# A Flamingo block with a mixture of experts: the routing table keeps token numbers alone, and the gate weights ride behind the gathered rows

## The chip, the cores and the metric

The kernel runs on 1 core of one Trainium2 chip. The metric is the device time of one execution in microseconds (us), lower is better. The times shown are medians of several executions on a chip.

## The reference

`x` is 4 x 512 tokens of width 256 (float32). The block does

```
x = x + tanh(g_xattn) * attention(layernorm(x), ctx)     # 16 heads of 64, 64 context rows a batch
x = x + tanh(g_ffn)   * moe(layernorm(x))
moe(f):  p = softmax(f @ gate_W)                          # 8 experts
         w, idx = top_k(p, 2);  w = w / sum(w)
         out = 0.5 * gelu(f @ shared_W + shared_b)
         for e: out += combine[:, e] * (gelu(f @ W1[e] + b1[e]) @ W2[e] + b2[e])
         layernorm(out) * gamma + beta
```

W1[e] is 256 x 1024 and W2[e] 1024 x 256. Each of the 2048 tokens goes to two experts, each with its own gate weight w.

## The kernel before, in words

Every engine has an instruction stream of its own, written by hand, and they meet in semaphores. Four stages follow each other:

1. Products that combine the projections with the context, up to about 75 us.
2. Attention over 16 tiles of 128 tokens (`attention_steps`). It leaves the normed rows twice: in `xn2_dram` (2048 x 256, one row a token) and transposed in `XN2T`. Under it the expert weights are loaded quarter by quarter (32 quarters of 128 x 1024, `W16`) and split into a high and a low float16 part: ScalarE writes the high part and a scaled copy (`split_high`, L290, L291), GpSimd the low part (`pool_low`, L298). `pool_lo` counts the finished quarters.
3. Routing. VectorE finds each token's two experts (L921 to L936), its place in the list sorted by expert (L957 to L965), and writes one-hots of the place: `eq_hi` says which of the 39 tiles of 128 places (L973), `OH_lo` which row in it (L982). `RH` is `eq_hi` times three factors: token number, and the gate weight as a high and a low float16 (L978 for the first choice, GpSimd's L533 for the second). TensorE multiplies `OH_lo` by `RH` (L1305, 32 products) and so has a table `tab` of 128 x 39 places: the token number and gate weight of each. Empty places have 0. VectorE turns it into `gidx` (rows to gather) and `sidx` (rows to scatter), and computes `etile`, the expert of each tile (L1011 to L1014). The last expert's four quarters (28 to 31) are split in this stage too; SP loads quarters 30 and 31 (L410) as `pool_lo` frees the two halves of `stage`. Beside this TensorE computes the shared expert's 16 tiles (`shared(t)`, L1196, L1198), ScalarE applies Gelu to them (L725), and SP stores them to `acc_rows` in four pieces (L414).
4. The mixture: 39 tiles of routed rows in 40 steps (`mixture_steps`, `mix`). Steps 0 to 3 and 36 to 39 are written out, steps 4 to 35 are a loop of 8 rounds of four. The steps overlap: in step i
   - GpSimd gathers the rows of tile i+2 (L546) into `xs`, two buffers, and scatters tile i-1 with an add into `acc_rows` (L567),
   - TensorE transposes the hidden values of tile i-1 (L1340), makes the first product of tile i (L1350), transposes the gathered rows of tile i+1 (L1319), and makes the second product of tile i-1 (L1362, L1366),
   - ScalarE does rounding of gathered rows (L717), Gelu (L743) and the high part of the hidden values (L748),
   - VectorE writes the index of tile i+2 (L999), evacuates the first product (L1036), forms the output of tile i-1 (L1046, L1050) and multiplies it by the gate weights `tab[:, 1, i-1]` (L1053), and then takes the low parts of the hidden values (L1025).

A last stage normalizes `acc_rows` and adds the residual. Every engine takes its instructions in order, so a wait holds what stands behind it. The gather of tile i+2 waited for this:

```
wait(pool, gi_ready, i + 1)      # its index column; in gather(), i is the tile gathered
wait(pool, xsT_mm, i - 1)        # the transposes of tile i - 2, which used the same buffer
```

## Time and profile before

| | |
|---|---|
| median of 3 runs | 530.38 us (529.75 to 531.59) |
| the profiled execution: its time, its span | 529.65 us, 527.9 us |
| mean granted TensorE clock over the span | 0.942 |
| busy share of the span: TensorE, VectorE, ScalarE, GpSimd | 85%, 67%, 58%, 52% |
| chain that ended last, by engine | PE 54%, DVE 20%, DMA 7%, POOL 6% |

In the profile PE is TensorE's matmuls and PEld its weight loads, DVE is VectorE, ACT ScalarE, POOL GpSimd and SP the engine that issues most transfers. L12 is line 12 of the kernel. Names with a q (DVEq) are instructions of an engine's queue, such as register work. The granted clock is 1.00 at 2.4 GHz and 0.50 at 1.2 GHz. A row of the timeline gives start, duration, engine, line, operation, output and inputs, a count, and in brackets the idle time before it with what ended it.

### The profile page before, as it was taken

How to read it: one execution, taken by the hardware profiler on the slowest of the kernel's cores; microseconds unless marked ns; L12 is line 12 of the kernel's file. 1: busy time of each engine (PE TensorE's matmuls, PEld its weight loads, DVE VectorE, ACT ScalarE, POOL GpSimd, SP SyncE). 2: the span in 40 equal slices, each digit the busy share in tenths (PEclk: the TensorE clock that was granted, in tenths of full speed). 3: DMA queues.
4: the chain of work that ended last, by engine and by line, in shares of the span. 5: the costliest groups of instructions: out<-in, count | busy, mean ns of one | idle time of the engine just before them, and what ended most of it. 6: DMA issues, size and time to landing. Idle time of an engine off the chain costs nothing.

```text
span 527.9 us, 10790 instructions
## 1 busy us (share of the span) xinstructions
PE 450.2 (85%) x2672; PEld 288.2 (55%) x2673; DVE 353.6 (67%) x808; ACT 308.1 (58%) x697; POOL 275.0 (52%) x263
## 2 busy tenths in 40 slices
PE   4898689999999985799999999999999999998000
PEld 3777257676777753546555555555555555554000
DVE  0778689989999459625666666666666666666283
ACT  1699778877788655035555555555555555555040
POOL 4455689888899848303344333333333333432163
PEclk9999999999999998579999999999999999999555
DMA  6943243333233444041222222222222222232432
GB/s 248 371 142 120 80 149 108 104 121 103 92 115 110 124 137 160 20 130 32 40 42 40 40 40 40 40 40 40 40 39 41 39 41 39 39 47 24 133 115 83
DMA packets 35261, 46.26 MB, mean 88 GB/s; under 512 B 3297, under 2 KB 30754, under 8 KB 35106
## 3 DMA queue, kind: packets, MB, share of 16 engines
q1 hardware_dynamic: 26064, 33.82, 19.6%
q0 software_dynamic: 7536, 10.36, 12.2%
q10 hardware_dynamic: 1634, 1.75, 1.1%
q8 instruction: 13, 0.21, 0.2%
q14 instruction: 14, 0.11, 0.1%
...
## 4 chain that ended last, share of the span: by engine, by line
PE 54%; DVE 20%; DMA 7%; POOL 6%; issue 6%; ACT 5%; DVEq 0%; POOLq 0%; SPq 0%; ACTq 0%
PE PS L1350 18%; PE PS L1362 13%; PE PS L1340 7%; PE PS L1366 6%; DVE mx L865 3%; DVE rsum L889 2%; DVE AT L878 2%; DMA stage<-L_ffn_W 2%; PE PS L1198 2%; POOL WE L298 2%; PE PS L1135 2%; DMA acc_rows<-AT,sslot 2%; PE PS L1319 2%; DVE AT L982 2%; POOL AT L492 1%
## 5 line engine op out<-in xcount | busy, mean ns | idle before, releaser
L743 ACT ACTIVATE AT<-PS,b1T 128x128 f32<-128x128 f32 x312 | 88.5, 366 | 93.5 <-PE PS L1340 93.5
L1025 DVE SCALAR_TENSOR_TENSOR AT<-AT 128x512 f16<-128x512 f32 x78 | 54.1, 693 | 82.7 <-ACT AT L748 82.7
L1350 PE MATMUL PS<-WE,R 128*128 x468 | 109.2, 384 | 0.0
L567 POOL DMA_INDIRECT acc_rows<-AT,sslot x39 | 62.9, 1613 | 88.5 <-DVE AT L1053 88.5
L1362 PE MATMUL PS<-WE,AT 128*128 x312 | 103.7, 379 | 3.2 <-ACT AT L748 1.8
L1366 PE MATMUL PS<-WE,AT 128*128 x312 | 85.1, 273 | 0.4 <-DVE AT L1025 0.2
L546 POOL DMA_INDIRECT AT<-xn_rows,gslot x39 | 38.7, 993 | 89.0 <-DVE gslot L999 77.6
L298 POOL TENSOR_TENSOR WE<-stage,WE 128x1024 f16<-128x1024 f32 (+1 forms) x32 | 69.6, 2180 | 19.7 <-ACT stage L291 19.3
L1350 PEld LDWEIGHTS PS<-WE,R 128*128 128x128 f16 x468 | 46.2, 99 | 48.2 <-issue 2.7
L1036 DVE COPY AT<-PS 128x512 f32<-128x512 f32 x78 | 50.0, 682 | 6.2 <-PE PS L1350 5.8
L748 ACT ACTIVATE AT<-AT 128x512 f16<-128x512 f32 x78 | 49.1, 629 | 2.5
L1362 PEld LDWEIGHTS PS<-WE,AT 128*128 128x128 f16 x312 | 30.5, 98 | 34.0 <-issue 5.0
L1340 PE MATMUL PS<-ident,AT 128*128 128x128 f32 x312 | 42.2, 278 | 2.8 <-issue 2.5
L1340 PEld LDWEIGHTS PS<-ident,AT 128*128 128x128 f32 x312 | 33.8, 141 | 14.8 <-issue 13.4
L290 ACT ACTIVATE WE<-stage 128x1024 f16<-128x1024 f32 (+1 forms) x32 | 33.8, 1058 | 7.3 <-DMA stage<-L_ffn_W 7.2
L492 POOL TENSOR_TENSOR AT<-AT,rinv 128x512 f32<-128x512 f32 x32 | 32.7, 1044 | 8.7 <-DVE rinv L893 8.2
L1263 PE MATMUL PS<-WE,AT 128*128 (+1 forms) x128 | 34.9, 273 | 0.8 <-DVE AT L878 0.8
L1217 PE MATMUL PS<-WE,BUF 128*128 128x512 f16 (+1 forms) x128 | 32.8, 378 | 3.0 <-DVE WE L809 2.1
L1264 PE MATMUL PS<-WE,AT 128*128 (+1 forms) x128 | 34.9, 273 | 0.0
L1265 PE MATMUL PS<-WE,AT 128*128 (+1 forms) x128 | 34.9, 273 | 0.0
L1366 PEld LDWEIGHTS PS<-WE,AT 128*128 128x128 f16 x312 | 30.4, 98 | 7.8 <-DVE AT L1025 1.2
L291 ACT ACTIVATE stage<-stage 128x1024 f32<-128x1024 f32 x32 | 33.7, 1052 | 0.0
...
## 6 DMA issues: line engine op xcount, KB each, us to landing
...
```

The source lines that it names most:

```text
L298: pool.tensor_tensor(at(W16[:, :, 1, :], k), stage[:, s, :], at(W16[:, :, 0, :], k), ALU.subtract).then_inc(pool_lo, 1)
L492: pool.tensor_tensor(w, w, r, ALU.mult).then_inc(p_ready, 1)
L546: pool.indirect_dma_start(xs[:, u, :], None, xn2_dram, bass.IndirectOffsetOnAxis(ap=gcol[u], axis=0)).then_inc(ga[u], 16)
L567: pool.indirect_dma_start(acc_dram, bass.IndirectOffsetOnAxis(ap=scol[s], axis=0), ys[:, s, :], None, compute_op=ALU.add).then_inc(sc[s], 16)
L743: m = act.activation(g32[:, j, :], PS[:, 2 + h, P * (j % 4):P * (j % 4 + 1)], ACT.Gelu, bias=b1T[:, bass.ds(e * HC + j, 1)], scale=1 / W_S ...
L748: act.activation(g16[:, 0, 4 * h:4 * h + 4, :].rearrange("p j n -> p (j n)"), g32[:, 4 * h:4 * h + 4, :].rearrange("p j n -> p (j n)"), AC ...
L1025: dve.scalar_tensor_tensor(g16[:, 1, part, :].rearrange("p j n -> p (j n)"), g32[:, part, :].rearrange("p j n -> p (j n)"), H_SCALE, g16[: ...
L1036: dve.tensor_copy(h32[:, BANK * h:BANK * (h + 1)], PS[:, h, :]).then_inc(h_ready, 1)
L1340: m = pe.transpose(PS[:, 2 + h, P * j:P * (j + 1)], h32[:, c0:c0 + P], ident[:, :])
L1350: m = pe.matmul(PS[:, h, :], xsT16[:, a, c, :], wp, start=(n == 0 and a == HIGH), stop=(n == 3))
L1362: pe.matmul(PS[:, 4, :].rearrange("p (a n) -> p a n", a=2), g16[:, HIGH, j, :], w, start=(j == 0), stop=False, skip_group_check=True)
L1366: m = pe.matmul(PS[:, 4, 0:D], g16[:, LOW, j, :], w[:, 0, :], start=False, stop=(j == HC - 1), skip_group_check=True)
```

## The change

- `RH` keeps the token number alone, for both choices, and VectorE makes both parts; the table's products have 39 columns instead of 117.
- The gate weights are written per token: GpSimd makes `cw`, for each token eight columns with the weight in the columns of its two experts, in five small operations. SP stores it behind each row of `xn2_dram`, which is now 264 wide. A gather brings the row and its eight weights. In each step of the mixture VectorE reads the tile's expert e and copies column D + e of the gathered rows to `w_tile` (`weights_of`), which L1079 (before: L1053) uses a step later. A gather now waits for `w_taken` as well, and `xs` lies in another place.
- GpSimd's low parts of quarters 28 and 29 move behind the one-hots. Quarters 30 and 31 move into the mixture: their high part to ScalarE at the end of steps 0 and 1, their low part to VectorE at the start of steps 1 and 2. TensorE no longer waits for all quarters ahead of the mixture, but in each step for those of its expert.
- `etile` is made ahead of the wait for the table.
- `pad_acc` is waited for earlier on GpSimd, ahead of the first write over `zero_rows`.

The diff, cut:

```
@@ -35,6 +35,7 @@
 BANK = 512
+ROW = D + EXPERTS
 QUARTERS = 4
-        assert PAIRS * P // 2 == 2048 and 2048 + PAIRS * 3 * MTILES // 2 <= 3920
+        assert PAIRS * P // 2 == 2048
         g16 = AT[:, 0:1024].bitcast(f16).rearrange("p (a j n) -> p a j n", a=2, j=HC)
@@ -115,6 +115,7 @@
                  for s in range(2)]
+        xs = BUF[:, 0:2 * ROW].rearrange("p (s n) -> p s n", s=2)
         eq_hi = BUF[:, 0:PAIRS * MTILES // 2].bitcast(f16).rearrange("p (n m) -> p n m", m=MTILES)
@@ -183,7 +185,7 @@
         cnt_ps = PS[:, 6, 256:256 + EXPERTS]
-        tab_ps = PS[:, 7, 256:256 + 3 * MTILES]
+        tab_ps = PS[:, 7, 256:256 + MTILES]
@@ -264,7 +266,9 @@
         out_t = out.rearrange("b (t p) d -> p (b t) d", p=P)
-        xn2_rows = xn2_dram.rearrange("(t p) d -> p t d", p=P)
+        xn2_rows = xn2_dram[:, 0:D].rearrange("(t p) d -> p t d", p=P)
+        cw_rows = xn2_dram[:, D:ROW].rearrange("(t p) e -> p t e", p=P)
+        cw = RT[0]
         acc_rows = acc_dram[0:TOKENS, :].rearrange("(t p) d -> p t d", p=P)
@@ -409,6 +413,10 @@
                                  ).then_inc(ld_last[q % QUARTERS], 16)
+                if k == 0:
+                    sp.wait_ge(cw_ready, 1)
+                    with nc.allow_non_contiguous_dma(reason="eight weights a token"):
+                        sp.dma_start(cw_rows, cw).then_inc(st_cw, 16)
                 tiles = slice(TPB * k, TPB * (k + 1))
@@ -523,18 +531,23 @@
+            pool.wait_ge(sinv_ready, 1)
+            pool.wait_ge(pad_acc, 16)
+            wide = [P, TILES, EXPERTS]
+            pool.tensor_scalar(wtok[:, 0, :], sm[:, 5, :], ACC_SCALE, None, ALU.mult).then_inc(wchain, 1)
+            pool.wait_ge(wchain, 1)
+            pool.tensor_tensor(wtok[:, 1, :], wtok[:, 0, :], share[:, :], ALU.mult).then_inc(wchain, 1)
+            pool.tensor_tensor(cw, RT[1], wtok[:, 0, :].unsqueeze(2).to_broadcast(wide), ALU.mult
+                               ).then_inc(wchain, 1)
+            pool.wait_ge(wchain, 2)
+            pool.tensor_tensor(cw2, RT[2], wtok[:, 1, :].unsqueeze(2).to_broadcast(wide), ALU.mult
+                               ).then_inc(wchain, 1)
+            pool.wait_ge(wchain, 4)
+            pool.tensor_tensor(cw, cw, cw2, ALU.add).then_inc(cw_ready, 1)
+            pool.wait_ge(oh_ready, PAIRS // 8)
             for v in range(2):
                 last_low(v)
-
-            pool.wait_ge(eq_ready, 1)
-            pool.wait_ge(o_mm, TILES)
-            n = slice(TILES, PAIRS)
-            for a, factor in enumerate((tokid[:, :], w16[:, 0, 1, :], w16[:, 1, 1, :])):
-                pool.tensor_tensor(RH[:, n, a, :], eq_hi[:, n, :],
-                                   factor.unsqueeze(2).to_broadcast([P, TILES, MTILES]), ALU.mult
-                                   ).then_inc(pool_oh, 1)
-            for v in range(2, QUARTERS):
-                last_low(v)
+            pool.wait_ge(st_cw, 16)
             for s in range(2):
@@ -543,13 +556,14 @@
                 alone(pool, g, pool_waits)
+                wait(pool, w_taken, i - 1)
+                alone(pool, g, pool_waits)
                 pool.indirect_dma_start(xs[:, u, :], None, xn2_dram,
...
-            pool.wait_ge(pad_acc, 16)
             for k in range(B):
@@ -707,6 +721,11 @@
+            def late_high(v):
+                act.wait_ge(ld_last[v], 16)
+                act.activation(W16[:, QUARTERS * (EXPERTS - 1) + v, 0, :], stage[:, v % 2, :], ACT.Copy, scale=W_SCALE
+                               ).then_inc(hi_done, 1)
+
             last_high(0)
@@ -724,8 +743,8 @@
                                ).then_inc(z_gelu, 1)
-                if t in (1, 5, 9):
-                    last_high(1 + t // 4)
+                if t == 1:
+                    last_high(1)
                 if t == 11:
@@ -756,6 +775,8 @@
                     hidden(1)
+                if static and i < 2:
+                    late_high(2 + i)
@@ -947,11 +968,7 @@
             link(dve.tensor_scalar(den, share[:, :], 1.0, None, ALU.add))
-            link(dve.reciprocal(sinv, den))
-            dve.tensor_scalar(wtok[:, 0, :], sinv, ACC_SCALE, None, ALU.mult)
-            link(dve.scalar_tensor_tensor(wtok[:, 1, :], share[:, :], ACC_SCALE, sinv, ALU.mult, ALU.mult))
-            link(dve.tensor_copy(w16[:, 0], wtok[:, :, :]))
-            link(dve.tensor_tensor(w16[:, 1], wtok[:, :, :], w16[:, 0], ALU.subtract))
+            dve.reciprocal(sinv, den).then_inc(sinv_ready, 1)
-            for k in (1, 0):
+            for k in range(CHOICES):
                 n = slice(TILES * k, TILES * (k + 1))
-                m = dve.tensor_tensor(eq_hi[:, n, :], iota_m[:, :].unsqueeze(1).to_broadcast(TM),
-                                      lohi[:, 1, n].unsqueeze(2).to_broadcast(TM), ALU.is_equal
-                                      ).then_inc(eq_ready, 1)
-            dve.wait_ge(eq_ready, 2)
-            for a, factor in enumerate((tokid[:, :], w16[:, 0, 0, :], w16[:, 1, 0, :])):
-                dve.tensor_tensor(RH[:, 0:TILES, a, :], eq_hi[:, 0:TILES, :], factor.unsqueeze(2).to_broadcast(TM),
-                                  ALU.mult)
+                dve.tensor_tensor(eq_hi[:, n, :], iota_m[:, :].unsqueeze(1).to_broadcast(TM),
+                                  lohi[:, 1, n].unsqueeze(2).to_broadcast(TM), ALU.is_equal).then_inc(eq_ready, 1)
+            for k in range(CHOICES):
+                n = slice(TILES * k, TILES * (k + 1))
+                dve.wait_ge(eq_ready, k + 1)
+                dve.tensor_tensor(RH[:, n, :], eq_hi[:, n, :], tokid[:, :].unsqueeze(2).to_broadcast(TM), ALU.mult)
             for n in range(0, PAIRS, 8):
@@ -1013,6 +1005,34 @@
             dve.wait_ge(etile_ready, 1)
+
+            dve.wait_ge(tab_mm, 1)
+            link(dve.tensor_copy(tab[:, 0, :], tab_ps))
+            link(dve.tensor_scalar(gidx[:, :], tab[:, 0, :], -1.0, 0.0, ALU.add, ALU.max))
+
+            def token_numbers(i, s, r):
+
+                wait(dve, ga[s], 16 * r)
+                dve.tensor_copy(gcol[s], col(gidx, i)).then_inc(gi_ready, 1)
+
+            def rows_low(i):
+
+                wait(dve, xsTh_ready, i + 1)
+                dve.tensor_tensor(xsT16[:, 1].rearrange("p c n -> p (c n)"), PS[:, 5, 0:D],
+                                  xsT16[:, 0].rearrange("p c n -> p (c n)"), ALU.subtract).then_inc(xsTl_ready, 1)
+
+            def weights_of(i, s, r, e):
+
+                wait(dve, ga[s], 16 * r)
+                dve.tensor_copy(w_tile[:, s:s + 1], xs[:, s, bass.ds(e + D, 1)]).then_inc(w_taken, 1)
+
+            token_numbers(0, 0, 0)
+            token_numbers(1, 1, 0)
+            link(dve.tensor_scalar(tab[:, 2, :], tab[:, 0, :], 0.0, None, ALU.is_equal))
+            link(dve.scalar_tensor_tensor(tab[:, 2, :], tab[:, 2, :], pad_row[:, :], tab[:, 0, :], ALU.mult,
+                                          ALU.add))
+            dve.tensor_scalar(sidx[:, :], tab[:, 2, :], -1.0, None, ALU.add).then_inc(route_ready, 1)
+            dve.wait_ge(route_ready, 1)
             rows_low(0)
...
@@ -1027,6 +1047,12 @@
+                if static and i in (1, 2):
+                    q = QUARTERS * (EXPERTS - 1) + 1 + i
+                    dve.wait_ge(hi_done, q + 1)
+                    low_written(dve, q - 1)
+                    dve.scalar_tensor_tensor(W16[:, q, 1, :], stage[:, q % 2, :], W_SCALE, W16[:, q, 0, :], ALU.mult,
+                                             ALU.subtract).then_inc(pool_lo, 1)
                 if not static or i + 2 < MTILES:
@@ -1050,8 +1076,10 @@
                     wait(dve, yb_ready, i)
-                    dve.tensor_scalar(ys[:, s, :], ys[:, s, :], col(tab[:, 1, :], i - 1), None, ALU.mult
+                    dve.tensor_scalar(ys[:, s, :], ys[:, s, :], w_tile[:, s:s + 1], None, ALU.mult
                                       ).then_inc(y_ready, 1)
+                if not static or i < MTILES:
+                    weights_of(i, u, g + 1, dve.value_load(col(etile, i), min_val=0, max_val=EXPERTS - 1))
                 if not static or i < MTILES:
@@ -1300,16 +1328,12 @@
                     pe.wait_ge(oh_ready, k // 8 + 1)
-                if k == TILES:
-                    pe.wait_ge(pool_oh, 3)
-                m = pe.matmul(tab_ps, OH_lo[:, k, :], RH[:, k, :, :].rearrange("p a m -> p (a m)"), start=(k == 0),
-                              stop=(k == PAIRS - 1))
+                m = pe.matmul(tab_ps, OH_lo[:, k, :], RH[:, k, :], start=(k == 0), stop=(k == PAIRS - 1))
             m.then_inc(tab_mm, 1)
...
             pe.wait_ge(etile_ready, 1)
-            pe.wait_ge(pool_lo, QUARTERS * EXPERTS)
@@ -1329,6 +1353,7 @@
                     e = pe.value_load(col(etile, i), min_val=0, max_val=EXPERTS - 1)
+                    wait(pe, pool_lo, e * QUARTERS + QUARTERS)
                 if static and i == 1:
@@ -1386,7 +1411,7 @@
     out = nc.dram_tensor("out", (B, S, D), f32, kind="ExternalOutput").ap()
-    xn2_dram = nc.dram_tensor("xn2_rows", (TOKENS, D), f32, kind="Internal").ap()
+    xn2_dram = nc.dram_tensor("xn2_rows", (TOKENS, ROW), f32, kind="Internal").ap()
     acc_dram = nc.dram_tensor("acc_rows", (TOKENS + P, D), f32, kind="Internal").ap()
...
     r = run_bass_kernel_spmd(nc, [arrays], core_ids=[0])
```

On VectorE, one step of the mixture's loop, from the wait for the second product (`y_mm`) on. Before (L999 is the index of the tile after next):

```order
L1046 ISA [waits sc1,y_mm]
L1046 SCALAR_TENSOR_TENSOR AT<-PS,XR 128x256
L1048 ISA
L1048 COPY sslot<-R 128x1
L1050 SCALAR_TENSOR_TENSOR AT<-PS,AT 128x256 [waits y1_ready]
L1053 ISA [waits yb_ready]
L1053 TENSOR_SCALAR AT<-AT,R 128x256
L1025 SCALAR_TENSOR_TENSOR AT<-AT 128x512 [waits gh_ready] x2
L999 ISA [waits ga1]
L999 COPY gslot<-R 128x1
```

And the same step now:

```order
L1072 ISA [waits sc1,y_mm]
L1072 SCALAR_TENSOR_TENSOR AT<-PS,XR 128x256
L1074 ISA
L1074 COPY sslot<-R 128x1
L1076 SCALAR_TENSOR_TENSOR AT<-PS,AT 128x256 [waits y1_ready]
L1079 TENSOR_SCALAR AT<-AT,w_tile 128x256 [waits yb_ready]
L1082 ISA
L1082 TENSOR_LOAD etile
L1082 ISA x2
L1027 ISA [waits ga0]
L1027 COPY w_tile<-BUF 128x1
L1045 SCALAR_TENSOR_TENSOR AT<-AT 128x512 [waits gh_ready] x2
```

The expert number's load (L1082) and the weight's copy (L1027) stand between the output and the low parts, behind the wait for `y_mm`.

On GpSimd, one step of the loop, gather and scatter. Before:

```order
L237 REGISTER_ALU [waits gi_ready]
L546 DMA AT<-xn_rows,gslot 128x256 [waits xsT_mm]
L237 REGISTER_ALU
L237 REGISTER_ALU [waits y_ready]
L567 DMA acc_rows<-AT,sslot 2176x256 [waits sc0]
```

Now:

```order
L239 REGISTER_ALU [waits gi_ready]
L561 DMA BUF<-xn_rows,gslot 128x264 [waits xsT_mm,w_taken]
L239 REGISTER_ALU
L239 REGISTER_ALU [waits y_ready]
L581 DMA acc_rows<-AT,sslot 2176x256 [waits sc0]
```

The gather has kept its place ahead of the scatter and has one more wait.

On GpSimd, from the end of attention to the first gather. Before:

```order
L521 MEMSET BUF 128x64
L298 TENSOR_TENSOR WE<-stage,WE 128x1024 [waits hi_done,scaled] x2
L533 TENSOR_TENSOR AT<-BUF,tokid 128x16x39 [waits o_mm,eq_ready]
L533 TENSOR_TENSOR AT<-BUF,w 128x16x39 x2
L298 TENSOR_TENSOR WE<-stage,WE 128x1024 [waits hi_done,scaled] x2
L546 DMA AT<-xn_rows,gslot 128x256 [waits gi_ready,st_xn2_1,st_xn2_0]
```

Now:

```order
L529 MEMSET BUF 128x64
L537 TENSOR_SCALAR wtok<-AT 128x16 [waits pad_acc,sinv_ready]
L539 TENSOR_TENSOR wtok<-wtok,share 128x16 [waits wchain]
L540 TENSOR_TENSOR BUF<-BUF,wtok 128x128
L543 TENSOR_TENSOR R<-BUF,wtok 128x128 [waits wchain]
L546 TENSOR_TENSOR BUF<-BUF,R 128x128 [waits wchain]
L302 TENSOR_TENSOR WE<-stage,WE 128x1024 [waits hi_done,scaled,oh_ready]
L302 TENSOR_TENSOR WE<-stage,WE 128x1024 [waits hi_done,scaled]
L561 DMA BUF<-xn_rows,gslot 128x264 [waits st_xn2_1,gi_ready,st_xn2_0,st_cw]
```

Two of the four splits (L298, now L302) and the three products (L533) are gone from here, the other two splits wait for the last one-hot, and the first gather waits for the store of the weights (`st_cw`).

## Rows read from the trace of the kernel before

**Rows 1.** Windows: length, busy us by engine (PE, PEld, DVE, ACT, POOL), granted clock, DMA.
```profile
192.00:196.00 4.00, 2.22 (x24) 1.29 (x22) 3.50 (x12) 1.05 (x2) 0.96 (x1) 1.00 0.39 131
207.40:231.30 23.90, 17.17 (x61) 9.88 (x62) 13.20 (x19) 2.41 (x9) 8.32 (x5) 0.50 0.21 58
240.00:480.00 240.00, 236.40 (x1392) 139.32 (x1390) 153.54 (x364) 139.99 (x405) 94.43 (x72) 1.00 0.25 39
```

**Rows 2.** Timeline of one step of the mixture's loop.
```profile
302.65 0.38 PE L1319 MATMUL PS<-ident,AT 128*128 128x128 f32 x2
...
305.14 0.99 POOL L546 DMA_INDIRECT AT<-xn_rows,gslot  x1 [1.81 <-DVE gslot L999]
...
305.79 0.42 DVE L1046 SCALAR_TENSOR_TENSOR AT<-PS,XR 128x256 f32<-128x256 f32 x1
...
306.82 0.35 DVE L1053 TENSOR_SCALAR AT<-AT,R 128x256 f32<-128x256 f32 x1
306.96 2.75 PE L1350 MATMUL PS<-WE,R 128*128 x12
...
308.02 1.59 POOL L567 DMA_INDIRECT acc_rows<-AT,sslot  x1 [1.89 <-DVE AT L1053]
308.74 0.69 DVE L1025 SCALAR_TENSOR_TENSOR AT<-AT 128x512 f16<-128x512 f32 x1 [1.56 <-ACT AT L748]
...
309.55 0.38 PE L1319 MATMUL PS<-ident,AT 128*128 128x128 f32 x2
```

**Rows 3.** Chain of waits, from routing to the gather of tile 2.
```profile
191.65 1.47 DVE BUF L922
...
197.01 0.17 DVE wtok L951
...
197.74 0.30 DVE BUF L957
...
199.36 1.89 DVE BUF L962
...
201.81 1.54 DVE BUF L973 x2
203.37 5.22 DVE AT L978 x3
208.59 8.40 DVE AT L982 x4
...
233.94 2.77 DMA AT<-xn_rows,gslot
```

**Rows 4.** Timeline of the mixture's first steps and of its last transposes.
```profile
227.68 4.55 PE L1350 MATMUL PS<-WE,R 128*128 x12
...
236.75 0.44 PE L1319 MATMUL PS<-ident,AT 128*128 128x128 f32 x2 [0.46 <-DMA AT<-xn_rows,gslot]
...
240.68 0.42 DVE L1046 SCALAR_TENSOR_TENSOR AT<-PS,XR 128x256 f32<-128x256 f32 x1 [1.83 <-PE PS L1366]
...
242.22 1.64 POOL L567 DMA_INDIRECT acc_rows<-AT,sslot  x1 [3.69 <-DVE AT L1053]
...
473.66 0.36 PEld L1319 LDWEIGHTS PS<-ident,AT 128*128 128x128 f32 x2
```

**Rows 5.** Instructions of L982: ns min/median/max, first and last start.
```profile
L982 DVE TENSOR_TENSOR AT<-BUF x4: 1211/2174/3139, 208.5 to 215.8; 128x1024 f16<-128x1024 f32 x4
```

**Rows 6.** DMA: queue (packets, MB, share of 16 engines), issue (KB, us to landing).
```profile
q0 software_dynamic: 7536, 10.36, 12.2%
...
gW<-L_ffn_gate_W ACTq DMA_DIRECT2D x1, 8.0 KB, 6.3
```

**Rows 7.** Timeline of GpSimd in routing.
```profile
199.08 2.13 POOL L298 TENSOR_TENSOR WE<-stage,WE 128x1024 f16<-128x1024 f32 x1 [6.12 <-ACT stage L291]
...
220.51 1.13 POOL L546 DMA_INDIRECT AT<-xn_rows,gslot  x1 [6.88 <-DVE gslot L999]
```

**Rows 8.** Instructions on `etile`: VectorE's load of an expert number, ns.
```profile
L1041 DVEq TENSOR_LOAD <-etile x39: 300/305/559, 237.7 to 487.1; - x39
```

30 lines of the change are left out of this document (11 added, 19 removed).

## The prediction

> **What bounds the kernel now.** The stages by windows come first [rows 1]: from 240 to 480 us TensorE is busy 236.40 of 240.00 us at a granted clock of 1.00. That is the mixture over 39 tiles of routed rows, and TensorE is its bound. Before it, from 207.4 to 231.3 us, TensorE is busy 17.17 of 23.90 us at 0.50: it waits for the routing table and then for the first gathered rows. One step of the mixture's loop is read from the timeline [rows 2]: the transposes of a tile's gathered rows (L1319) start at 302.65 and the next tile's at 309.55; between them lie the second product of the tile before (L1362, L1366), then on VectorE its output (L1046 at 305.79 to L1053, which ends at 307.17), then the scatter on GpSimd (308.02). The gather for the tile that is transposed at 309.55 was issued before all this, at 305.14. From a gather's issue to the transposes that had waited for it went 2.81 us (233.94 [rows 3] to 236.75 [rows 4]); by that these rows were there at 307.95, with 1.6 us to spare. This spare time is what the change touches.
>
> **The table.** The chain of waits [rows 3] goes through VectorE. Terms, after minus before:
> - L922 takes 1.47 us where an operation of its size takes 0.30 (L957); it lasts until GpSimd's weight split ends. That split moves behind the one-hots: -1.17.
> - L951 to L954 go to GpSimd: from 197.01 to 197.74, -0.73.
> - L962 takes 1.89 where L951 takes 0.17: again beside a split that moves away, -1.7. GpSimd's five small weight operations come at that place instead and may hold one VectorE operation or two, each up to about 0.3: +0.4.
> - L978, three products in 5.22 us, become two. Their price without GpSimd beside them isn't in the trace; between L973's 0.77 and the present 1.74 each, I take 0.8, since L973 has the same 624 elements and ran with little beside it: -3.6.
> - L982, four one-hots in 8.40 us: the shortest took 1.21 [rows 5], the others ran beside splits: 4.84, -3.56.
>
> So the one-hots end about 10.4 us earlier, at 206.6. The table's 32 products shrink from 117 to 39 columns, and `etile` is made while they run; I count nothing for both, because the gather isn't released by them any more. It now also waits for (a) two splits on GpSimd, 2.13 each [rows 7], behind the last one-hot (211), and (b) the store of the gate weights. SP issues that store only behind the load of quarter 30, which waits for the first split: about 209.5. It is 2048 pieces of 32 bytes. Its price isn't in the trace. Low end: hidden under the second split. High end: 128 pieces for each of 16 engines at the mean packet of the software queue (12.2% of 16 x 527.9 us over 7536 packets, 0.137 us) [rows 6], 17.5 us. Nearest by size of piece is `gW`, 256 pieces of 32 bytes, 6.3 us to landing [rows 6], which I take: 215.8, and 0.9 for GpSimd to start (it took 0.85 from 307.17 to 308.02 [rows 2]). First gather at 216.7 where it was at 220.51 [rows 7]: **-3.8 us** (-9 to +10). The Trainium skill, "DMA: Bandwidth & Descriptors", section Specifications, says that transfers under 512 bytes are done as a read-modify-write; that speaks for the upper half. From the first gather on the chain is as before: transposes, the last shared tile, the store of its rows, gather of tile 2 [rows 3].
>
> The rest at nothing: quarters 30 and 31 are split in steps 0 to 2 of the mixture (ScalarE one operation, VectorE one of twice L1025's size, about 1.3, each), under the waits found below; without that cover it would be up to 2.6. TensorE's per-step wait on `pool_lo` (its queue is far ahead while it waits) and SP's accumulator stores, now behind the first split (the gather of tile 2 waits for the last of them, which waits for the last shared tile anyway), cost nothing. Rows of 1056 instead of 1024 bytes: under 0.1 a gather.
>
> **The mixture.** A gather of tile i+2 must now wait for `w_taken`, because the weight of tile i sits in the row buffer that it overwrites. VectorE takes that weight in step i behind L1053 of tile i-1, so behind the second product of tile i-1. The gather leaves its early place (305.14) for one behind the output, and the transposes of tile i+2 stand on TensorE ahead of the second product of tile i. That closes a loop, once a step:
> - Transposes to the next output. In the step where TensorE had waited for a gather (236.75) the output began at 240.68: 3.93 [rows 4], against 3.14 in a step without such a wait [rows 2]. TensorE's queue loads the expert number (about 0.3, plus register work) only once the wait is over. I take 3.93, since the wait will be there in each step.
> - Output to GpSimd's start: 305.79 to 308.02, 2.23 in the loop [rows 2]; 240.68 to 242.22, 1.54 in written-out steps [rows 4].
> - The weight's copy: TENSOR_LOAD 0.305 [rows 8], register work of nearly as much (my estimate), a copy of 0.17 (as L951) and gaps, less the 0.35 of L1053 under which the queue works: 0.42.
> - Gather issue to transposes: 233.94 to 236.75, 2.81 [rows 3, 4].
>
> Sum: 9.39 in the loop, 8.70 written out. The wait binds for tiles 3 to 38: 32 in the loop, 4 outside: 32 x 9.39 + 4 x 8.70 = 335.3 us from the transposes of tile 2 to those of tile 38. Now it is 236.9 (236.75 to 473.66 [rows 4]). **+98.4 us.** TensorE will idle about 2 to 3 us a step; what is late next is only the scatter, by a gather's issue of about 1 us, and its semaphore is asked two steps on.
>
> Here the skill has a rule against the change. First the row: the scatter, issued in the same place on GpSimd, ran over the start of VectorE's L1025 (308.74) and took 1.59 [rows 2], and 1.64 at 242.22 [rows 4]: nothing as long as L1025 shows in either. The Trainium skill, "SBUF — State Buffer", section "SBUF: two separate sides", says that GpSimd can't write a DMA's descriptors while VectorE holds the shared port pair. By that each gather could wait for up to one L1025 (0.69): 36 x 0.69, 25 us more, about 649. I go by the row.
>
> **Sum.** The profiled execution took 529.65 us (span 527.9), 0.1% under the median of 530.38. 529.65 - 3.8 + 98.4 = 624.3; I say **625 us**. Loop steps of 8.7 to 10.3 (GpSimd's start 0.6 sooner, or a landing and copy 0.9 longer) and the table's ends give **600 to 655**.
>
> **Rivals.**
> 1. The wait costs a part only: TensorE restarts at once (3.14) and GpSimd starts as fast in the loop as in written-out steps (1.54). Step 3.14 + 1.54 + 0.42 + 2.81 = 7.91 in all 36: 285, +48, **574 us**. For it: each was seen somewhere. Against: the step with a wait shows 3.93, and the loop step 2.23. Chance 0.08.
> 2. The wait is covered and only the table counts: **526 us**, down to 521, faster. It decides whether the gather is issued 2.81 before 309.55, by 306.74. L1053, which stands ahead of the copy, ends at 307.17, and copy and start follow. For it: the spare 1.6 us, and VectorE could take the weight early if its queue allowed it. Against: the queue is in order. Chance 0.04.
> 3. TensorE's clock falls to 1.2 GHz in the mixture. At 0.50 [rows 1] the 12 products of L1350 took 4.55 us (227.68 [rows 4]) against 2.75 at the full clock (306.96 [rows 2]), 1.65 times. The 3.14 us from transposes to output become 5.2, a step 11.4: 36 steps 412 us, +175, **700 us**. Against: TensorE kept 1.00 while busy 2.22 of 4.00 us [rows 1], and it would be busy two thirds of each step. Chance 0.05. The Trainium skill, "TensorE: Matmul & The Clock Gate", section "What's actually happening", says that the throttled state is the default and activity releases it; idle time in each of 36 steps is what could bring it back.
> 4. The small store takes its high end, 17.5 us: the first gather comes at 230, +9.5 instead of -3.8, **638 us**. Inside the range. Chance 0.08.
>
> **Numbers.** My forecast without rival 4 has 0.75. Range 600 to 655 holds forecast and rival 4, 0.83; outside are rivals 1 to 3. About 0.3% is what a measurement here can tell. Faster by more than that: 0.04 (rival 2). Within: 0.01. Slower: 0.95.
>
> **What would show it.** Right: in the mixture the gather's idle time released by the weight's copy on VectorE, not by `gslot`; TensorE idle before the transposes with the gather as releaser, about 1.5 to 2.5 us a step in some 36 steps; transposes 9 to 10 us apart; issue idle between transposes and second product; busy share of TensorE near two thirds at clock 1.00. In the table: L922 and L962 at 0.3 and 0.2, one-hots 1.1 to 1.2 each, gather released by the DMA of the weights. Wrong: transposes still 6.6 us apart, or a gather issued before the output; a clock of 0.50 past 240 us; a first gather later than 221.

## The result and the profile after

| | before | after |
|---|---|---|
| median (of 4 and 4 runs on one chip) | 530.28 us | 678.8 us (674.3 to 681.54) |
| ratio, 95% interval | | 1.2802 [1.2755, 1.2848] |
| profiled execution: time, span | 529.65, 527.9 us | 674.3, 672.5 us |
| mean granted clock over the span | 0.942 | 0.898 |
| transposes of tile 2, of tile 38 | 236.75, 473.88 us | 233.02, 615.29 us |

The direction was right, the size was not: 625 us was forecast (600 to 655). The span grew by 144.6 us. It divides at two starts of the transposes of gathered rows (L1343, before L1319): up to tile 2, -3.7 us; the 36 steps from tile 2 to tile 38, 382.3 instead of 237.1, +145.1; the tail, 57.2 instead of 54.0, +3.2. So all of the loss is in the step: 10.62 us, where it was 6.59 and 9.39 (8.70 in four of them) was forecast. (Ratios leave disturbed executions out, which medians don't: 5 of 13 in e8, at 535.8 to 537.4 us, and 3 of 6 in e10 below, at 529.8 to 532.4.)

Windows of the kernel after, the stretches of [rows 1]: length, then busy time of PE, PEld, DVE, ACT and POOL, granted clock, DMA share, GB/s.

```profile
207.40:231.30 23.90, 13.54 (x52) 7.03 (x51) 7.13 (x15) 5.52 (x17) 6.71 (x5) 0.79 0.66 191
240.00:480.00 240.00, 173.45 (x868) 92.73 (x868) 103.40 (x252) 86.81 (x249) 70.95 (x46) 0.89 0.16 26
```

In the mixture TensorE is busy 173 of 240 us instead of 236, and its clock is no longer 1.00 but 0.89. The table of waits, after: who waited for whom, us in total, times, longest.

```profile
POOL BUF L561 <- DVE w_tile L1027: 274.5, 37, 13.5
...
PE PS L1343 <- DMA BUF<-xn_rows,gslot: 105.3, 38, 10.1
...
DVE w_tile L1027 <- issue: 19.4, 39, 0.8
```

This is the forecast's loop: the gather (L561) waits for the weight's copy (L1027), and TensorE for the gather. The timeline of two steps of the loop, after. L1343 transposes the gathered rows, L1387 is the second product, L1072 to L1079 the output, L1045 the low part of the hidden values.

```profile
340.87 0.69 PE L1343 MATMUL PS<-ident,BUF 128*128 128x128 f32 x2 [2.50 <-DMA BUF<-xn_rows,gslot]
...
341.77 0.61 PE L1387 MATMUL PS<-WE,AT 128*128 x1 [0.21 <-issue]
...
344.26 0.38 PE L1387 MATMUL PS<-WE,AT 128*128 x1
...
345.88 0.42 DVE L1072 SCALAR_TENSOR_TENSOR AT<-PS,XR 128x256 f32<-128x256 f32 x1 [3.36 <-PE PS L1391]
...
348.21 0.69 DVE L1045 SCALAR_TENSOR_TENSOR AT<-AT 128x512 f16<-128x512 f32 x1 [0.42 <-ACT AT L767]
348.61 1.16 POOL L561 DMA_INDIRECT BUF<-xn_rows,gslot  x1 [7.37 <-DVE w_tile L1027]
...
349.90 0.69 DVE L1045 SCALAR_TENSOR_TENSOR AT<-AT 128x512 f16<-128x512 f32 x1 [1.00 <-ACT AT L767]
...
350.08 1.98 POOL L581 DMA_INDIRECT acc_rows<-AT,sslot  x1 [0.30 <-issue]
...
351.64 0.44 PE L1343 MATMUL PS<-ident,BUF 128*128 128x128 f32 x2 [2.44 <-DMA BUF<-xn_rows,gslot]
...
355.62 0.42 DVE L1072 SCALAR_TENSOR_TENSOR AT<-PS,XR 128x256 f32<-128x256 f32 x1 [2.58 <-PE PS L1391]
...
356.54 0.35 DVE L1079 TENSOR_SCALAR AT<-AT,w_tile 128x256 f32<-128x256 f32 x1
...
357.39 0.15 DVE L1027 COPY w_tile<-BUF 128x1 f32 x1 [0.50 <-issue]
...
357.87 0.69 DVE L1045 SCALAR_TENSOR_TENSOR AT<-AT 128x512 f16<-128x512 f32 x1 [0.32 <-ACT AT L767]
358.37 1.05 POOL L561 DMA_INDIRECT BUF<-xn_rows,gslot  x1 [6.31 <-DVE w_tile L1027]
...
361.38 0.69 PE L1343 MATMUL PS<-ident,BUF 128*128 128x128 f32 x2 [2.54 <-DMA BUF<-xn_rows,gslot]
```

Read the second step (351.64 to 361.38, 9.74 us) against the forecast's terms: transposes to output 3.98 (3.93 forecast); output to the end of the weight's copy 1.27 + 0.65; to GpSimd's start 0.83 (together 2.75; 2.23 + 0.42 forecast); gather to transposes 3.01 (2.81). The first step (340.87 to 351.64, 10.77 us) has another reason: its products take 0.61 to 0.64 us each up to 344.26, and 0.38 after it, so transposes to output last 5.01. That is TensorE at 1.2 GHz after 2.50 us idle, and again at 2.4 GHz later in the same step. Steps near 9.75 and near 10.7 us alternate in the middle of the mixture; the first ten take 9.3 to 12.2, the last four 11.4 to 13.0.

The timeline of routing, after:

```profile
198.71 1.53 DVE L990 TENSOR_TENSOR BUF<-iota_m,BUF 128x624 f16<-128x624 f32 x2
200.16 1.52 DVE L995 TENSOR_TENSOR AT<-BUF,tokid 128x624 f16<-128x624 f16 x2
201.59 4.62 DVE L998 TENSOR_TENSOR AT<-BUF 128x1024 f16<-128x1024 f32 x4
...
206.30 4.37 POOL L302 TENSOR_TENSOR WE<-stage,WE 128x1024 f16<-128x1024 f32 x2 [8.19 <-DVE AT L998]
...
209.04 0.51 SPq L419 DMA_DIRECT2D xn_rows<-BUF  x1
...
213.92 1.13 POOL L561 DMA_INDIRECT BUF<-xn_rows,gslot  x1 [3.25 <-DMA xn_rows<-BUF]
...
220.14 0.66 PE L1343 MATMUL PS<-ident,BUF 128*128 128x128 f32 x2 [10.12 <-DMA BUF<-xn_rows,gslot]
```

The one-hots end at 206.2 (206.6 forecast), and the small store is on its way from 209.04 to 213.6 (4.6 us where 6.3 was taken). So the first gather goes out at 213.92, 6.6 us earlier than before and not 3.8. But its rows are used only at 220.14, 6.2 us later, where before it took 3.6 (220.51 [rows 7] to 224.10, the line below): SP had meanwhile issued the load of quarter 31 and 0.5 MB stores of `acc_rows`, and the chip moves 191 GB/s in this stretch (58 before [rows 1]). Tile 2 has -3.7 in the end, by two misses that cancel. The transposes of tile 0, before:

```profile
224.10 0.63 PE L1319 MATMUL PS<-ident,AT 128*128 128x128 f32 x2
```

### The profile page after: what moved, and what is told of

Same layout as the page of the kernel before. It is cut to its first block, busy times and chain, and to the rows that moved or that the text cites. A ratio compares the mean times of both kernels' runs of the same rounds, so it can differ in the third digit from the quotient of the medians.

```text
span 672.5 us, 11034 instructions
## 1 busy us (share of the span) xinstructions
PE 489.9 (73%) x2672; PEld 295.8 (44%) x2673; DVE 358.0 (53%) x843; ACT 306.3 (46%) x695; POOL 284.0 (42%) x263
## 4 chain that ended last, share of the span: by engine, by line
PE 31%; DMA 22%; DVE 18%; issue 15%; POOL 5%; ACT 4%; DVEq 4%; POOLq 1%; SPq 0%; ACTq 0%
DMA BUF<-xn_rows,gslot 18%; PE PS L1387 14%; PE PS L1391 7%; PE PS L1343 3%; DVEq L1082 3%; DVE AT L1076 2%; DVE mx L886 2%; DVE rsum L910 2%; DVE AT L899 2%; POOL WE L302 2%; PE PS L1163 1%; POOL AT L500 1%; PE PS L1226 1%; DMA stage<-L_ffn_W 1%; DMA WE<-L_xattn_Wk 1%
## 5 line engine op out<-in xcount | busy, mean ns | idle before, releaser
L561 POOL DMA_INDIRECT BUF<-xn_rows,gslot x39 | 43.8, 1123 | 278.1 <-DVE w_tile L1027 274.5
L1387 PE MATMUL PS<-WE,AT 128*128 x312 | 135.3, 465 | 16.6 <-issue 14.8
L1391 PE MATMUL PS<-WE,AT 128*128 x312 | 99.3, 318 | 0.1
L1343 PE MATMUL PS<-ident,BUF 128*128 128x128 f32 x78 | 21.6, 370 | 105.3 <-DMA BUF<-xn_rows,gslot 105.3
L581 POOL DMA_INDIRECT acc_rows<-AT,sslot x39 | 76.1, 1952 | 28.6 <-DVE AT L1079 17.6
L1045 DVE SCALAR_TENSOR_TENSOR AT<-AT 128x512 f16<-128x512 f32 x78 | 54.0, 692 | 54.0 <-ACT AT L767 53.9
L1072 DVE SCALAR_TENSOR_TENSOR AT<-PS,XR 128x256 f32<-128x256 f32 x39 | 16.5, 424 | 121.4 <-PE PS L1391 121.4
L302 POOL TENSOR_TENSOR WE<-stage,WE 128x1024 f16<-128x1024 f32 (+1 forms) x30 | 63.9, 2135 | 19.5 <-ACT stage L295 10.9
L1387 PEld LDWEIGHTS PS<-WE,AT 128*128 128x128 f16 x312 | 35.5, 114 | 76.5 <-issue 56.9
L736 ACT ACTIVATE R<-PS 128x256 f16<-128x256 f32 x39 | 14.9, 383 | 108.3 <-PE PS L1343 108.3
L1343 PEld LDWEIGHTS PS<-ident,BUF 128*128 128x128 f32 x78 | 9.5, 170 | 124.0 <-DMA BUF<-xn_rows,gslot 63.7
L1021 DVE TENSOR_TENSOR R<-PS,R 128x256 f16<-128x256 f32 x39 | 16.5, 424 | 45.1 <-ACT R L736 45.1
L1391 PEld LDWEIGHTS PS<-WE,AT 128*128 128x128 f16 x312 | 35.6, 114 | 8.9 <-DVE AT L1045 1.2
L1291 PE MATMUL PS<-WE,AT 128*128 (+1 forms) x128 | 34.9, 273 | 0.8 <-DVE AT L899 0.8
```

The source lines that it names most:

```text
L302: pool.tensor_tensor(at(W16[:, :, 1, :], k), stage[:, s, :], at(W16[:, :, 0, :], k), ALU.subtract).then_inc(pool_lo, 1)
L561: pool.indirect_dma_start(xs[:, u, :], None, xn2_dram, bass.IndirectOffsetOnAxis(ap=gcol[u], axis=0)).then_inc(ga[u], 16)
L581: pool.indirect_dma_start(acc_dram, bass.IndirectOffsetOnAxis(ap=scol[s], axis=0), ys[:, s, :], None, compute_op=ALU.add).then_inc(sc[s], 16)
L1045: dve.scalar_tensor_tensor(g16[:, 1, part, :].rearrange("p j n -> p (j n)"), g32[:, part, :].rearrange("p j n -> p (j n)"), H_SCALE, g16[: ...
L1343: m = pe.transpose(PS[:, 5, P * c:P * (c + 1)], xs[:, u, P * c:P * (c + 1)], ident[:, :])
L1387: pe.matmul(PS[:, 4, :].rearrange("p (a n) -> p a n", a=2), g16[:, HIGH, j, :], w, start=(j == 0), stop=False, skip_group_check=True)
```

## The experiments

All times are against the kernel before on the same chip. "36 steps" goes from the transposes of tile 2 to those of tile 38 in the profiled execution.

| kernel | median us | ratio, 95% | tile 2 at | 36 steps | one step | mean clock |
|---|---|---|---|---|---|---|
| e2 late wait alone | 666.58 | 1.256 [1.249, 1.264] | 237.32 | 371.6 | 10.32 | 0.873 |
| e3 number ahead | 666.47 | 1.259 [1.250, 1.268] | 236.73 | 372.3 | 10.34 | 0.881 |
| e4 filler | 648.48 | 1.227 [1.219, 1.235] | 235.59 | 351.5 | 9.76 | 0.959 |
| e12 late wait, filler | 624.74 | 1.175 [1.171, 1.180] | 240.31 | 329.4 | 9.15 | 0.940 |
| e5 take early | 537.57 | 1.017 [1.014, 1.020] | 232.50 | 248.3 | 6.90 | 0.951 |
| e6 splits back | 536.28 | 1.015 [1.011, 1.020] | 231.95 | 244.9 | 6.80 | 0.934 |
| e7 store ahead | 533.86 | 1.011 [1.008, 1.014] | 230.56 | 246.6 | 6.85 | 0.950 |
| e8 splits behind gathers | 528.62 | 0.998 [0.995, 1.001] | | | | |
| e9 take between | 529.96 | 1.000 [0.998, 1.002] | 233.44 | 240.5 | 6.68 | 0.947 |
| e10 all moved | 526.83 | 0.984 [0.980, 0.988] | 224.14 | 240.6 | 6.68 | 0.953 |
| e11 before, extra load | 533.13 | 1.004 [1.002, 1.007] | 237.41 | 240.9 | 6.69 | 0.928 |
| e13 before, load and waits | 535.29 | 1.011 [1.009, 1.013] | 237.36 | 242.9 | 6.75 | 0.932 |

**The wait alone.** To the kernel before:

```diff
                 wait(pool, xsT_mm, i - 1)
                 alone(pool, g, pool_waits)
+                wait(pool, y_ready, i - 2)
+                alone(pool, g, pool_waits)
                 pool.indirect_dma_start(xs[:, u, :], None, xn2_dram,
```

> The kernel before, with one wait added: the gather of tile i+2 also waits for y_ready of tile i-1, on which nothing of it depends. Wait theory: this wait alone makes most of the loss. A step is 3.98 from transposes to output, 1.38 output, 0.85 GpSimd's start, 2.8 to 3.0 gather: 9.0 to 9.2 at the full clock, up to 10 with stretches at half clock; 36 steps, so 530 + 36 x (2.5 to 3.4): 620 to 652 us. The rest up to 678.8 would be the weight's copy and the expert number behind it (0.65 a step) and its share of the clock. Rival (the wait is covered, something else in the change costs): 530 to 545 us.

666.6 us, above the range: one wait, with no weight copied, no table changed and no row widened, makes 136 of the 148 us. So the loss is the wait's. But the mechanism lacked a term.

**The number ahead.** In the changed kernel VectorE loads the number for the weight ahead of the output's wait, not behind the output:

```diff
                 if not static or i + 1 < MTILES:
                     rows_low(i + 1)
+                if not static or i < MTILES:
+                    own = dve.value_load(col(etile, i), min_val=0, max_val=EXPERTS - 1)
...
-                    weights_of(i, u, g + 1, dve.value_load(col(etile, i), min_val=0, max_val=EXPERTS - 1))
+                    weights_of(i, u, g + 1, own)
```

> The changed kernel, the load of tile i's expert number moved ahead of the output of tile i-1 on VectorE, the weight's copy left behind it. The copy should then start at once behind L1079: 0.50 us less on the loop in each of 36 steps, 18 us, and a little more if the shorter stall lets TensorE keep its clock: 645 to 662 us. If the load were hidden already, no difference from 678.8.

12 us came off, less than expected. The load did cost what was expected, but most of that was lost again where the clock acts. On the mean of the 36 steps, the way from the end of the output to the gather's start takes 0.88 us where the changed kernel takes 1.47: 0.59 less a step, 21 us. But transposes to output take 5.18 us instead of 4.74, and the granted clock from 240 to 480 us is 0.87 instead of 0.89. GpSimd's rows of the kernel after, and then of e3, by line: operation, count, busy us, mean ns, idle before.

```profile
L581 POOL DMA_INDIRECT acc_rows<-AT,sslot x39 | 76.1, 1952 | 28.6 <-DVE AT L1079 17.6 <-issue 11.0
L561 POOL DMA_INDIRECT BUF<-xn_rows,gslot x39 | 43.8, 1123 | 278.1 <-DVE w_tile L1027 274.5 <-DMA xn_rows<-BUF 3.3 <-issue 0.3
```

```profile
L581 POOL DMA_INDIRECT acc_rows<-AT,sslot x39 | 62.3, 1598 | 27.5 <-DVE AT L1081 16.5 <-issue 11.0
L561 POOL DMA_INDIRECT BUF<-xn_rows,gslot x39 | 39.4, 1009 | 287.2 <-DVE w_tile L1027 283.5 <-DMA xn_rows<-BUF 3.4 <-issue 0.3
```

A step of e3, VectorE and GpSimd:

```profile
344.38 0.99 POOL L561 DMA_INDIRECT BUF<-xn_rows,gslot  x1 [6.00 <-DVE w_tile L1027]
344.57 0.69 DVE L1045 SCALAR_TENSOR_TENSOR AT<-AT 128x512 f16<-128x512 f32 x1 [1.00 <-ACT AT L767]
...
345.68 1.59 POOL L581 DMA_INDIRECT acc_rows<-AT,sslot  x1 [0.30 <-issue]
```

Here the gather starts ahead of VectorE's L1045 and the scatter between two of them; they take 0.99 and 1.59 us, though L1045 runs beside the rest of the gather. In the changed kernel they start while L1045 runs. The gather at 358.37 finds 0.19 us of it left and takes 1.05, the one at 348.61 finds 0.29 left and takes 1.16, the scatter at 350.08 finds 0.51 left and takes 1.98. So each takes longer by what is left of L1045, less 0.13. The Trainium skill, "SBUF — State Buffer", section "SBUF: two separate sides", has it that one of VectorE and GpSimd holds the shared port pair for its whole instruction and that GpSimd can't write a DMA's descriptors meanwhile; these rows agree. The price is 0.11 us on the mean gather and 0.35 on the mean scatter, not the 0.69 of a whole L1045, because the issues come late in it.

**The clock.** In the changed kernel, ahead of the transposes, so where TensorE waits for rows:

```diff
                 if not static or i + 1 < MTILES:
+                    for n in range(FILL):        # FILL = 7, written to a bank that nothing uses
+                        pe.matmul(PS[:, 7, :], xsT16[:, HIGH, 0, :], W16e[:, 0, 0, HIGH, 0:BANK], start=True, stop=True)
                     transpose_rows(g + (u + 1) // 2, 1 - u)
```

> The changed kernel, with 7 extra products of 128x128 by 128x512 on TensorE in each step, written to an unused bank, ahead of the transposes that wait for the gather. They leave no result. They take 7 x 0.22 = 1.5 us at the full clock, inside the 2.4 us for which TensorE is idle there. Clock theory (stretches at half clock, brought by that idle time, are worth 10.62 - 9.75 = 0.87 us a step): the clock stays at 1.00 and the steps are all about 9.75 us: 36 x 0.87 = 31 us less, 640 to 655 us. Rival (the long steps have another cause, such as the gather meeting VectorE's operations): no faster than 674.

Seven useless products a step make the kernel 30 us faster. The steps of the loop take 9.5 to 9.9 us now (the last four 10.3 to 10.8), and the granted clock from 240 to 480 us is 1.00. The gain lies where TensorE works: on the mean of the 36 steps, transposes to output take 3.91 us instead of 4.74, and none of the other three terms changes by more than 0.03. The mean step of 9.76 is close to the 9.74 of the full-clock step read above. So the miss of 1.23 us a step (10.62 against 9.39) divides into 0.86 for the clock and 0.37 for terms that I took too small.

**The wait, at full clock.** The same seven products in e2:

> The kernel before with the gathers' wait for the output of the tile before (666.6 us), and seven filler products 128x512 a step on TensorE, which nothing uses, where it waits for the gathered rows. Theory (the loop's period is the wait's chain at full clock, and half clock adds 0.8 to 0.9 us a step to it): the same 25 to 32 us come off as came off the changed kernel: 634 to 642 us. Rival (the clock is a thing of the changed kernel alone, or the fillers' gain there was another one): 660 to 672 us.

More came off than expected, 42 us. Here too it came off between transposes and output, 3.97 us a step instead of 5.12. A step of its loop, timeline of e12 (L1357 are the fillers, L1048 and L1055 the output, L548 the gather):

```profile
375.16 0.44 PE L1321 MATMUL PS<-ident,AT 128*128 128x128 f32 x2
...
379.18 0.42 DVE L1048 SCALAR_TENSOR_TENSOR AT<-PS,XR 128x256 f32<-128x256 f32 x1 [2.46 <-PE PS L1370]
...
380.21 0.35 DVE L1055 TENSOR_SCALAR AT<-AT,R 128x256 f32<-128x256 f32 x1
...
381.39 0.99 POOL L548 DMA_INDIRECT AT<-xn_rows,gslot  x1 [6.07 <-DVE AT L1055]
...
382.23 1.67 PE L1357 MATMUL PS<-WE,R 128*128 128x512 f16 x7
...
384.31 0.43 PE L1321 MATMUL PS<-ident,AT 128*128 128x128 f32 x2 [0.41 <-DMA AT<-xn_rows,gslot]
```

4.02 + 2.21 + 2.92 = 9.15, where the forecast had 3.93 + 2.23 + 2.81 = 8.97 for the wait without a weight. Against e4's 9.76 the weight's load, its copy and the slower gather cost 0.61 a step (0.42 taken).

**The weight taken early.** If the wait is the loss, taking the weight ahead of everything else in its step must give it back. The wait for `y_ready` has to come with it: without it the copy could overwrite a weight that L1079 hasn't used yet, and such a version (e1) is not correct and has no time. In the changed kernel:

```diff
+                if not static or i < MTILES:
+                    wait(dve, y_ready, i - 1)
+                    weights_of(i, u, g + 1, dve.value_load(col(etile, i), min_val=0, max_val=EXPERTS - 1))
                 if not static or i + 2 < MTILES:
                     token_numbers(i + 2, u, g + 1)
...
-                if not static or i < MTILES:
-                    weights_of(i, u, g + 1, dve.value_load(col(etile, i), min_val=0, max_val=EXPERTS - 1))
```

> The changed kernel with one thing moved: VectorE takes tile i's weight at the start of step i (behind a wait for y_ready of tile i-2, long there), ahead of the index column of tile i+2, and no longer behind the output of tile i-1. Wait theory: the gather goes back to its early place, the transposes are 6.6 us apart again, TensorE's clock stays at 1.00 in the mixture, and what is left is the table's gain of 3.7 us as the changed kernel's trace shows it: 524 to 528 us. Rival (longer rows, the changed gather or TensorE's wait on pool_lo cost by themselves): the mixture stays above 7.5 us a step, 560 us or more.

141 of the 148 us are gone, and the clock is at 1.00 from 240 to 460 us with no filler. But it is 9 us slower than before, not 2 to 6 faster. Tile 2 keeps its gain of 4.2 us; the step takes 6.90 instead of 6.59. Three kernels looked for this in the front first. To e5, in e6, GpSimd splits quarter 28 ahead of the small operations and 29 to 31 behind the one-hots, with the high parts under the shared expert and none in the mixture:

```diff
+            last_low(0)
...
-            for v in range(2):
+            for v in range(1, QUARTERS):
...
-                if t == 1:
-                    last_high(1)
+                if t in (1, 5, 9):
+                    last_high(1 + t // 4)
...
-                if static and i < 2:
-                    late_high(2 + i)
...
```

> As e5_take_early, and the last expert's splits back in their old places on ScalarE and GpSimd (none in the mixture, none held until the last one-hot). Theory (the smaller table carries the gain, the moved splits only shift it): VectorE's L943, L979 and two one-hots are held by GpSimd again, about 6.5 us more, but the first gather no longer stands behind two splits of 4.4 us and the weights' store leaves early: the first gather at 213 to 216 against 213.9, 524 to 529 us. Rival (the moved splits carry the gain): 530 us or more.

With no split left in the mixture nothing sure changed: 1.3 us less, inside the spread. The late splits do slow the step from tile 3 to tile 4 (7.43 us in e5, 7.29 in e7, 6.28 in e6 and before). By the profiled executions the 36 steps of e5 are 3.4 us longer than those of e6, but those of e7, which has the same late splits, only 1.7.

To e5, in e7, SP issues the small store first, and GpSimd waits for the accumulator stores behind the gathers of tiles 2 and 3:

```diff
+            sp.wait_ge(cw_ready, 1)
+            with nc.allow_non_contiguous_dma(reason="eight weights a token"):
+                sp.dma_start(cw_rows, cw).then_inc(st_cw, 16)
...
-            for k in range(B):
-                pool.wait_ge(st_acc[k], 16)
...
+                if static and i == 1:
+                    for k in range(B):
+                        pool.wait_ge(st_acc[k], 16)
```

> As e5_take_early, with the store of the gate weights ahead of the load of quarter 30 on SP, and GpSimd's wait for the accumulator's stores behind the gathers of tiles 2 and 3. The small store (4.6 us to landing in the changed kernel's trace) then ends near 203, the first gather goes when the splits end (210.7 + 0.5) instead of 213.9, and the gather of tile 2 isn't held by the last accumulator store: 3 to 5 us less than e5_take_early, 520 to 523 us. If the small store was hidden behind the rest of the start: within 1 us of e5_take_early.

This gave 3.7 us, less than expected. To e7, in e8:

```diff
-            pool.wait_ge(oh_ready, PAIRS // 8)
-            for v in range(2):
-                last_low(v)
...
             gather(0, 1)
+            for v in range(2):
+                last_low(v)
```

> As e7_store_ahead, with the two splits of GpSimd behind the gathers of tiles 0 and 1. VectorE's small operations behind the one-hots are no longer held (two of them took 1.5 and 1.8 us), the first gather goes at about 209, and its rows don't meet the backlog of SP's transfers, which now waits for the splits: 2 to 4 us less than e7_store_ahead, 517 to 521 us. If the start is bound by the last shared tile and its store instead: no difference from e7_store_ahead.

It gave about 5 more by the medians, 7 by the ratios; the time expected, 517 to 521 us, was not reached (its own profiled execution lies 7 us above its median, so I don't read places in it). All three leave the step alone, and with it the cause.

**Where the take stands.** The timeline of VectorE in a step of e5 (L1065 is the copy of h, L1366 TensorE's transposes of it):

```profile
339.32 0.15 DVE L1027 COPY w_tile<-BUF 128x1 f32 x1 [0.72 <-issue]
...
339.68 1.29 DVE L1065 COPY AT<-PS 128x512 f32<-128x512 f32 x2
...
340.50 1.25 PE L1366 MATMUL PS<-ident,AT 128*128 128x128 f32 x8 [0.49 <-DVE AT L1065]
```

The number's load and the copy stand ahead of the copies of h, and TensorE comes too early for those. The rows of these transposes, before and then in e5, by line: busy us, mean ns, idle before.

```profile
L1340 PE MATMUL PS<-ident,AT 128*128 128x128 f32 x312 | 42.2, 278 | 2.8 <-issue 2.5
L1366 PE MATMUL PS<-ident,AT 128*128 128x128 f32 x312 | 44.7, 280 | 8.0 <-DVE AT L1065 6.4 <-DVE WE L1054 0.8 <-issue 0.5
```

TensorE's idle time there is 8.0 us, 6.4 of it released by that copy, where it was 2.8. So the take went into the gap in which VectorE waits for ScalarE between its two low parts, and takes the weight of the next tile there (that of tile 0 is taken ahead of the mixture):

```diff
                     hidden_low(0)
+                    if not static or i + 1 < MTILES:
+                        wait(dve, y_ready, i)
+                        weights_of(i + 1, 1 - u, g + 1 + u, dve.value_load(col(etile, i + 1), min_val=0, max_val=EXPERTS - 1))
                     hidden_low(1)
```

> The kernel with the weight taken early (537.6 us), but the weight of tile i+1 is taken in step i between VectorE's two low parts of g, where it stands idle 0.9 to 1.0 us for ScalarE, instead of at the start of step i+1 ahead of the copies of h. Theory (the 7 us over the kernel before come from the number load and the copy, 0.3 to 0.5 us a step ahead of the copies of h on VectorE, for which TensorE's transposes of h wait, so that the step takes 6.9 us instead of 6.57): the step goes back to 6.5 to 6.65 us, 36 of them give back 9 to 12 us, 526 to 530 us. Rival (VectorE or TensorE has too much per step wherever the take stands, or the loss is in the front and the tail): 534 to 538 us.

7.6 us back, the step is at 6.68 (6.5 to 6.65 expected), the time at that of the kernel before. Timeline of VectorE in e9, with TensorE's next transposes of h (L1367):

```profile
353.10 0.69 DVE L1046 SCALAR_TENSOR_TENSOR AT<-AT 128x512 f16<-128x512 f32 x1 [1.36 <-ACT AT L767]
353.95 0.15 DVE L1027 COPY w_tile<-BUF 128x1 f32 x1 [0.16 <-issue]
354.80 0.69 DVE L1046 SCALAR_TENSOR_TENSOR AT<-AT 128x512 f16<-128x512 f32 x1 [0.69 <-ACT AT L767]
...
357.40 1.09 PE L1367 MATMUL PS<-ident,AT 128*128 128x128 f32 x8 [0.51 <-issue]
```

The copy lies in the gap, and the second low part still waits 0.69 us for ScalarE after it: on VectorE the take is hidden. The step isn't quite back, though. Over the 24 steps from tile 10 to tile 34, far from the late splits, it is 6.66 us on the mean, against 6.57 before and 6.82 in e5. What makes this last 0.1 us a step isn't shown. One candidate is TensorE, whose queue now also waits for `pool_lo` in each step, just ahead of the transposes of h. Its idle time there, released by nothing that the profile shows, is 0.51 us in the last row (0.47 to 0.54 in the steps of the loop that show it), and in a row of the kernel before it is 0.41 (0.36 to 0.41):

```profile
358.57 1.09 PE L1340 MATMUL PS<-ident,AT 128*128 128x128 f32 x8 [0.41 <-issue]
```

No run has that wait alone.

**All of it.** e8 with the take between:

> The version with the table alone, the small store ahead of load 30, two splits behind the first gathers (528.6 us), with the take between the two low parts of g as well. Theory: what the take gives back in the loop (9 to 12 us) adds to what the front already gained: 516 to 521 us, 2% under the kernel before. Rival (take not the cause): 527 to 530 us.

By the ratio this is the version that beats both, 1.6% under the kernel before (1.2 to 2.0%), where 2% was expected. The median of all six executions, 526.8 us, is only 0.6% under it and misses the 516 to 521 expected. GpSimd and TensorE at its first gathers, timeline of e10 (L557 is the gather):

```profile
209.40 1.13 POOL L557 DMA_INDIRECT BUF<-xn_rows,gslot  x1 [10.80 <-DVE gslot L1014]
210.84 0.95 POOL L557 DMA_INDIRECT BUF<-xn_rows,gslot  x1 [0.30 <-issue]
211.81 4.20 POOL L302 TENSOR_TENSOR WE<-stage,WE 128x1024 f16<-128x1024 f32 x2
...
212.51 0.66 PE L1343 MATMUL PS<-ident,BUF 128*128 128x128 f32 x2 [2.00 <-DMA BUF<-xn_rows,gslot]
```

The gather is released by its index, not by a store or a split, and goes out 11.1 us before [rows 7]; its rows are used 3.1 us later. In this profiled execution (521.37 us) tile 2 comes 12.6 us earlier, the steps give 3.5 back.

**What the early take cost.** The kernel before with an extra number load and a 128x1 copy at the step's start (e11), and with the two waits of the early take as well (e13):

```diff
+                if not static or i < MTILES:
+                    wait(dve, y_ready, i - 1)               # e13 alone
+                    x = dve.value_load(col(etile, i), min_val=0, max_val=EXPERTS - 1)
+                    wait(dve, ga[u], 16 * (g + 1))          # e13 alone
+                    dve.tensor_copy(w2[:, u:u + 1], tab[:, 1, bass.ds(x, 1)])
                 if not static or i + 2 < MTILES:
                     token_numbers(i + 2, u, g + 1)
```

> The kernel before, with nothing of the change but one more number load and one more 128x1 copy on VectorE at the start of each step, ahead of the copies of h; the copied value is used by nothing. Theory: 0.3 to 0.4 us a step, 37 steps, 539 to 545 us against 529 of before. Rival (the loss of the early take comes from the wider rows, from TensorE or from the front): 528 to 532 us.

> The kernel before with the extra number load and 128x1 copy (533.1 us), and with the two waits that the early take has beside them, for the output of the tile two before and for the gathered rows of this tile, both long over when VectorE comes to them. Theory (the rest of what the early take costs a step, 6.90 us against 6.69, is VectorE's work for two more waits on a count worked out in a register, also ahead of the copies of h): the step comes to 6.85 to 6.95 us, 537 to 542 us. Rival (the rest is in the dynamic address into the gathered rows, the wider rows, or TensorE): 531 to 535 us.

3 and 5.5 us: each is a part, neither reaches its expectation. Of the 11.2 us by which the 36 steps of e5 are longer, load and copy make 3.8 and the two waits 1.9. Between 1.7 and 3.4 can be the late splits (e7 and e5 against e6). What makes the other 2 to 4 us stays open. TensorE's wait on `pool_lo` in each step is a candidate that was not tried; the copy's source at an address from a register was not tried by itself, since in the kernel before it would read rows that a gather overwrites.

## Why the prediction was right and wrong

- **The table, -3.8 us: -3.7, by two misses.** L990 at 0.8, L995 at 0.8, the one-hots and the splits came as written. The small store took 4.6 us instead of 6.3, and GpSimd started 0.3 us behind it and not 0.9, so the first gather came 2.8 us before the forecast's 216.7. The forecast took the chain behind the first gather to be as before; but its rows took 6.2 us to their use instead of 3.6, behind transfers that SP had started meanwhile, to which the forecast gave nothing. That -3.7 met -3.8 is luck. Rival 4 (the high end of the store) was wrong, and by its own terms, 209.5 + 17.5 + 0.9, its first gather would come at 227.9, not at 230.
- **The mechanism of the mixture: right.** The gather is released by the weight's copy, TensorE idles 2.3 to 3.3 us a step before the transposes, with the gather as releaser, and issue idle stands between transposes and second product. e2 shows the wait as the cause, e5 that without it 141 us are gone.
- **Its size: wrong, the step that failed.** 32 x 9.39 + 4 x 8.70 = 335.3 us became 36 x 10.62 = 382.3. These 47 us and 3 in the tail are the whole miss of the profiled execution (674.3 us against 624.3). Two parts of it: the terms at full clock were 9.76 by e4 (weight's load, copy and gather 0.61 instead of 0.42, the wait's own chain 9.15 instead of 8.97; no written-out step was shorter): 16 us. The rest, 31 us, is the clock, and e4 took 30 off.
- **The clock stood among the rivals as all or nothing** (700 us, chance 0.05), against it the argument that TensorE kept 1.00 while busy 2.22 of 4.00 us [rows 1]. That was one row of 4 us; it couldn't speak for 36 steps with 2.5 us idle in each. What came lay between: part of a step at 0.50 in about every second step, and the mean clock 0.89. The section "What's actually happening" of the Trainium skill's "TensorE: Matmul & The Clock Gate" names activity as what releases the throttled state; e4 and e12 agree, with 1.00 as soon as the idle time was filled. Taken as a partial case, 0 to 2 us a step, it would have brought the range to about 700.
- **The port rule**, for which the forecast counted nothing, held in part. Its row, a scatter that began ahead of L1025, couldn't speak against it: the wait comes when the issue starts while VectorE already works. The gathers moved to such a place and paid 0.11 us each, 4 us in all, not the 25 of the alternative at 649.
- **"The rest at nothing"** held for what lay under the wait, and for that alone. Where the wait is gone it shows: in the kernel before, a number load and a copy on VectorE cost 0.10 us a step (e11) and two semaphore waits 0.05 more (e13), the late splits cost 1.7 to 3.4 us, and 0.1 us a step stays even in e9.
- Rivals 1 and 2 were wrong: no step was as short as 7.91, and the gather never came before the output.
